# The row maximum subtracted from the attention scores by a TensorE product instead of a VectorE subtraction

### Which function is being tuned?

```python
q, k, v = (qkv[0], qkv[1], qkv[2])
scale = HD ** (-0.5)
attn = jnp.einsum('bhnd,bhmd->bhnm', q, k) * scale
attn = jnp.where(mask[:, None, :, :], attn, -1000000000.0)   # first layer; the second: causal, -inf
attn = jax.nn.softmax(attn, axis=-1)
out = jnp.einsum('bhnm,bhmd->bhnd', attn, v)
...
x = x + gate_msa[:, None, :] * _attention(h, ...)
```

### Which lines change?

The row maximum is written as bfloat16. TensorE multiplies minus the identity (bfloat16) with that maximum, broadcast over 64 columns each, and accumulates the 128 x 512 product onto the scores in their bank. ScalarE's exp reads the bank and writes SBUF, where it worked in place in SBUF before. In TensorE's order the product of unit u+1 stands after the transposes of unit u and before the scores of unit u+2. The scores' matmuls leave the accumulation open, and in the first layer only the first of eight has the start flag. The semaphore for "scores shifted" is now raised by TensorE; a bank is free for new scores once exp has read it, not once VectorE has subtracted.

```diff
--- before.py
+++ after.py
@@ -108,7 +108,8 @@
         self.mv = sb("ln_moments", [P, TG, 2], F32)
         self.ve = sb("ln_var_eps", [P, TG], F32)
         self.rstd = sb("ln_rstd", [P, TG], F32)
-        self.mx = sb("row_max", [P, 2, 2 * HP], F32)
+        self.mx = sb("row_max", [P, 2, 2 * HP], BF16)
+        self.negb = sb("minus_identity_bf16", [P, P], BF16)
         self.rinv = sb("row_sum_inverse", [P, 2, 2 * HP], F32)
         self.psum = ctx.enter_context(nc.psum_tensor("psum", [P, 8, 512], F32))
         self.kb_dram = nc.dram_tensor("key_bias_rows", [SEQS, SEQ], F16, kind="Internal").ap()
@@ -360,6 +361,7 @@
             dve.tensor_reduce(m.parmask[:, :], m.identf[:, :].rearrange("p (a two d) -> p two a d", two=2, d=HD),
                               AX.XY, ALU.add)
             dve.tensor_copy(m.identb[:, :], m.identf[:, :])
+            dve.tensor_scalar(m.negb[:, :], m.identf[:, :], -1.0, None, ALU.mult)
 
             dve.tensor_tensor(m.pick[:, :], m.identf[:, 0:KD], m.identf[:, LO_ROW:LO_ROW + KD], ALU.add)
             dve.wait_ge(s_qb, 32)
@@ -863,14 +865,18 @@
                 if masked and u == 0:
                     act.wait_ge(s_qs, g + 1)
                 act.wait_ge(s_sub, UG * g + u + 1)
+                if positive(UG * g + u - 1):
+                    act.wait_ge(s_tfull, UG * g + u - 1)
                 p = m.scores[:, u % 2, :]
+                ps = m.psum[:, S_BANK[u % 2], :]
                 if not masked:
-                    act.activation(p, p, ACT.Exp, scale=SM_SCALE).then_inc(s_prob, 1)
+                    act.activation(p, ps, ACT.Exp, scale=SM_SCALE).then_inc(s_prob, 1)
                     return
                 v = p.rearrange("p (a s k) -> p a s k", a=HP, s=2)
+                pv = ps.rearrange("p (a s k) -> p a s k", a=HP, s=2)
                 for ab in range(2):
                     seq = 2 * (u // 2) + ab
-                    last = act.activation(v[:, :, ab, :], v[:, :, ab, :], ACT.Exp,
+                    last = act.activation(v[:, :, ab, :], pv[:, :, ab, :], ACT.Exp,
                                           scale=m.gscale[:, parity, seq:seq + 1])
                 last.then_inc(s_prob, 1)
 
@@ -984,7 +990,7 @@
                     pe.wait_ge(s_qdma, N_QD * (g + 1))
                     pe.wait_ge(s_kdma, N_KD * (g + 1))
                 if positive(UG * g + u - 1):
-                    pe.wait_ge(s_sub, UG * g + u - 1)
+                    pe.wait_ge(s_prob, UG * g + u - 1)
                 b = m.psum[:, S_BANK[u % 2], :]
                 if not masked:
                     pe.matmul(b.rearrange("p (a k) -> p a k", k=SEQ), m.identb[:, :],
@@ -998,8 +1004,16 @@
                         c0 = (2 * p + ab) * SEQ
                         last = pe.matmul(b[:, c0:c0 + SEQ], q_st[parity][0:ROWS, pair, seq * P:(seq + 1) * P],
                                          k_st[parity][0:ROWS, pair, seq * SEQ:(seq + 1) * SEQ],
-                                         start=masked, stop=True, skip_group_check=not masked)
+                                         start=(masked and p == 0 and ab == 0), stop=False,
+                                         skip_group_check=True)
                 last.then_inc(s_scores, 1)
+
+            def less_max(g, u):
+
+                pe.wait_ge(s_max, UG * g + u + 1)
+                pe.matmul(m.psum[:, S_BANK[u % 2], :].rearrange("p (a k) -> p a k", k=SEQ), m.negb[:, :],
+                          m.mx[:, u % 2, :].unsqueeze(2).to_broadcast([P, 2 * HP, SEQ]), start=False, stop=True,
+                          skip_group_check=True).then_inc(s_sub, 1)
 
             def probs_t(s, u):
 
@@ -1079,11 +1093,16 @@
                 if (name, g) == ("Q0", 1):
                     for u in range(2):
                         scores(0, u, 0)
+                    for u in range(2):
+                        less_max(0, u)
                 fill(name, g, g, take(lead_work(name, g), last_reader(LEAD[:n], name)))
 
             def body(s):
                 for u in range(UG):
                     probs_t(s, u)
+                    unit = ahead(s, u, 1)
+                    if unit and not (s.first and u == 0):
+                        less_max(*unit[:2])
                     unit = ahead(s, u, 2)
                     if unit:
                         scores(*unit)
@@ -1155,18 +1174,10 @@
             def row_max(g, u):
 
                 dve.wait_ge(s_scores, UG * g + u + 1)
+                if positive(UG * g + u - 1):
+                    dve.wait_ge(s_sub, UG * g + u - 1)
                 ps = m.psum[:, S_BANK[u % 2], :].rearrange("p (a k) -> p a k", k=SEQ)
                 dve.tensor_reduce(m.mx[:, u % 2, :], ps, AX.X, ALU.max).then_inc(s_max, 1)
-
-            def less_max(g, u):
-                n = UG * g + u
-                dve.wait_ge(s_max, n + 1)
-                if positive(n - 1):
-                    dve.wait_ge(s_tfull, n - 1)
-                ps = m.psum[:, S_BANK[u % 2], :].rearrange("p (a k) -> p a k", k=SEQ)
-                dve.tensor_tensor(m.scores[:, u % 2, :].rearrange("p (a k) -> p a k", k=SEQ), ps,
-                                  m.mx[:, u % 2, :].unsqueeze(2).to_broadcast([P, 2 * HP, SEQ]),
-                                  ALU.subtract).then_inc(s_sub, 1)
 
             def head_outputs(u):
 
@@ -1245,7 +1256,6 @@
                     query_scale(0, 0)
                     for u in range(2):
                         row_max(0, u)
-                        less_max(0, u)
                 for c in range(KD):
                     q_lo(g, lead_work(f"Q{c}", g), c)
                 for c in range(KD - g):
@@ -1258,8 +1268,6 @@
                         row_max(*unit[:2])
                     if done:
                         inverse_sums(*done)
-                    if unit:
-                        less_max(*unit[:2])
                     if done:
                         norm(*done)
                     if u == 3 and s.has_next:
```

### Where does the old version spend its time?

One profiled execution on the slowest core, in us unless ns is written; L12 is line 12 of the kernel. 1 busy time (PEld: TensorE's weight loads), 2 busy tenths in 40 slices (PEclk: granted clock), 3 DMA queues, 4 the chain that ended last, 5 costly groups with the idle time before them and its releaser, 6 DMA issues. The chain is left out here.

```text
span 1830.2 us, 38718 instructions
## 1 busy us (share of the span) xinstructions
PE 1539.6 (84%) x12760; PEld 962.3 (53%) x12760; DVE 1489.8 (81%) x3384; ACT 945.8 (52%) x1707; POOL 823.5 (45%) x688
## 2 busy tenths in 40 slices
PE   4277877877776999999976888888888599999998
PEld 3156665655664444445433566666666344444454
DVE  7668888989896888888865899999999677777775
ACT  2167878787784333333214777777777322333332
POOL 5157676777762411111112787777876311111110
PEclk9689999999998999999997999999999799999999
DMA  8233333242431000000004243243343000000001
GB/s 280 50 74 86 77 80 86 70 94 61 104 76 44 4 1 0 0 0 0 0 1 98 63 101 86 69 102 71 85 93 86 24 12 24 23 23 23 23 23 35
DMA packets 89259, 103.00 MB, mean 56 GB/s; under 512 B 17698, under 2 KB 63588, under 8 KB 89188
## 3 DMA queue, kind: packets, MB, share of 16 engines
q1 hardware_dynamic: 89188, 102.09, 22.3%
HBM read 18.13 MB, written 8.40 MB: 14 GB/s over the span
## 5 line engine op out<-in xcount | busy, mean ns | idle before, releaser
L1437 ACT ACTIVATE stacked_qk<-psum,vectors 128x512 f32<-128x512 f32 x256 | 176.1, 688 | 339.0 <-PE psum L1473 337.0
L1473 PE MATMUL psum<-modulated,mlp_w_hi 128*128 128x512 f16 x1024 | 264.5, 381 | 8.3 <-DVE mlp_w_lo L531 8.3
L1486 PE MATMUL psum<-stacked_qk,mlp_w_hi 128*128 128x512 f16 x1024 | 268.0, 379 | 0.0
L1380 POOL TENSOR_TENSOR normed_or_scaled<-normed_or_scaled,modulation 128x512 f32<-128x512 f32 x64 | 65.8, 1049 | 351.0 <-DVE normed_or_scaled L1551 351.0
L798 POOL TENSOR_TENSOR probs_t<-mlp_w_hi,probs_t 128x512 f16<-128x512 f32 x128 | 148.1, 1157 | 160.1 <-ACT probs_t L889 160.1
L798 POOL TENSOR_TENSOR mlp_w_hi<-mlp_w_hi 128x512 f16<-128x512 f32 x128 | 148.3, 1159 | 95.5 <-ACT mlp_w_hi L889 95.3
L1159 DVE TENSOR_REDUCE row_max<-psum 128x8 f32<-128x512 f32 x256 | 174.9, 683 | 15.7 <-PE psum L999 14.5
L1583 DVE TENSOR_TENSOR stacked_qk<-stacked_qk 128x512 f16<-128x512 f32 x256 | 177.3, 693 | 8.8
L1167 DVE TENSOR_TENSOR scores<-psum,row_max 128x512 f32<-128x512 f32 x256 | 176.4, 689 | 1.0
L1010 PE MATMUL psum<-identity_f,scores 128*128 128x128 f32 x1024 | 158.6, 278 | 20.9 <-ACT scores L873 14.4
L882 ACT ACTIVATE mlp_w_hi<-psum 128x512 f32<-128x512 f32 x256 | 153.1, 598 | 43.4 <-PE psum L1010 40.5
(11 more groups left out here) (157 smaller groups left out, 3322.6 us busy)
## 6 DMA issues: line engine op xcount, KB each, us to landing
stacked_qk<-split_qk SPq DMA_DIRECT2D x384, 128.0 KB, 2.3
stacked_qk<-split_qk SPq DMA_DIRECT2D x384, 64.0 KB, 2.0
x_tokens<-in_x SPq DMA_DIRECT2D x4, 2048.0 KB, 9.3
out_x<-x_tokens SPq DMA_DIRECT2D x16, 512.0 KB, 2.9
split_qk<-in_L_cond_ada_w SPq DMA_DIRECT2D x1, 1536.0 KB, 12.5
stacked_qk<-in_L_cond_Wada SPq DMA_DIRECT2D x2, 768.0 KB, 10.2
split_qk<-in_L_cond_fc_w SPq DMA_DIRECT2D x1, 1024.0 KB, 5.5
stacked_qk<-in_L_cond_fc_w SPq DMA_DIRECT2D x1, 1024.0 KB, 4.8
```

The costliest lines, as they stand in the source:

```text
L1437: act.activation(act32[:, b % NG, :], m.psum[:, b % H_BANKS, :], func, bias=m.vcol(bias1, b), scale=1.0 / MLP_SCALE).then_inc(s_act, 1)
L1473: last = pe.matmul(m.psum[:, b % H_BANKS, :], w_1(w, k, b), m.ht[:, s.parity, h, k, :], start=(i == 0), stop=(i == len(terms) - 1))
L1486: last = pe.matmul(m.psum[:, Y_BANK[fo], :], w_2(w, j, fo), hid[:, h, j, :], start=(j == 0 and i == 0), stop=(j == JM - 1 and i == 2))
```

### How fast was the old version?

| | |
|---|---|
| time, median of 3 runs | 1830.51 us (1828.42 to 1833.7) |
| profiled execution, its span | 1830.2 us |
| TensorE busy | 1539.6 us (84%) |
| VectorE busy | 1489.8 us (81%) |
| ScalarE busy | 945.8 us (52%) |
| GpSimd busy | 823.5 us (45%) |
| VectorE row maximum (L1159), 256 of them | 174.9 us, 683 ns each |
| VectorE subtraction (L1167), 256 of them | 176.4 us, 689 ns each |

### Did it help?

The edit saved 0.55% of the run time.

The changed kernel took 1822.86 us (median of 4 runs, 1819.42 to 1823.23), the kernel before 1832.11 us (4 runs, 1828.42 to 1835.86). The ratio is 0.9945, with a 95% interval of 0.9928 to 0.9961: 0.55% faster, 9 us, where 33 us were forecast. The profiled execution had a span of 1821.5 us.

What follows compares the result with a forecast made beforehand. VectorE was taken to bound attention, then TensorE: 200 us stretches shrink to 190.5 (first layer) and 194.5 us (second), saving 21 and 12 us, 33 together, with MLP unchanged. Predicted 1798 us, range 1768 to 1822.

Steps and rivals of the forecast that it cites:

- VectorE limits before the change.: Attention stages: VectorE is the limit, busy 187.34 of 200 us in the second layer, 177.64 in the first.
- The relief: Second layer's attention: dropping the subtraction takes 39.4 us off VectorE, leaving about 148 us of load in 200.
- The price of the product.: TensorE in attention: one more 512-column product per unit, 0.22 us each, 12.5 us for 57 units.
- TensorE then becomes the limit.: Second layer's attention: with the product TensorE has 182 us of work in the 200 us stretch and sets the limit.
- The longest wait that was left: Second layer's attention: TensorE's 9.7 us idle on the values' low half, counted as work VectorE hands over late.
- No new wait of weight.: Attention units: row maximum normally finished about a unit earlier, bank released by an already awaited exp; no weighty new wait.
- The other side: All 256 attention units: product adds 0.22 us plus some 0.1 us waiting, ending near 1840 us; slower by over 0.3%: 0.10.

### Why was the prediction right in direction and wrong in size?

The main cause of the measured outcome: in the attention stages the pace is set by loops of handovers through all engines, each in its program order, and the next loop lay 0.3 us of a 28 us group (eight units) behind VectorE's. The change shortened VectorE's loops and ran into one that holds the first 16.1 us of GpSimd's work in a group, which it does not touch. With two GpSimd instructions a group cut from 1.04 to 0.29 us each, the changed kernel fell from 1822.9 to 1799.6 us and the kernel before only from 1831.4 to 1822.8; the change alone is then worth 23 us, not 9. This is shown for the second layer, where the cut is worth 0.80 us a group in the changed kernel and 0.21 in the kernel before; in the first layer (0.70 and 0.44) GpSimd's share is shown only in part. About half of the 9 us measured, some 4.5 us, comes from something else, fewer falls of TensorE's clock (below). The forecast had no part in that, so this half of the gain is luck.

- **VectorE limits before the change.** Right for the second layer: 94% busy, TensorE waiting for it, and 1.5 us less on GpSimd worth only 0.21 us a group. In the first layer GpSimd shared in it (0.44 us). The relief was put at the subtractions' full length, 8 x 0.69 = 5.5 us a group; VectorE's busy time fell by 4.5 us (26.4 to 21.9 in the second layer), as the instructions had overlapped with their neighbours.
- **The price of the product.** The size was right: 0.21 us each on TensorE, 24.04 to 25.72 us of work a group. Its effect was not: in the steady groups the product is all but free. Without it (and with nothing subtracted) the changed kernel took 1825.1 us, not less than 1822.9; added to the kernel before alone, it changed nothing (1830.4 us, ratio 0.9984 to 1.0003).
- **"TensorE then becomes the limit."** This is the step that failed. The forecast took TensorE's work to set the pace once VectorE was relieved; it built a stretch as TensorE's work plus the idle time left, and guessed that left-over as 12 and 18 us in 200. For the same work it came to 15.4 us in the second layer (2.17 us x 7.09 groups) and 25.7 in the first (3.78 x 6.81). The sum of work and idle time always comes out right, whoever sets the pace: 1.7 us more work and 2.0 us less idle time look as if the product had eaten the gain, and the kernel without the product, with clean groups of 27.93 us beside 27.89, shows that it had not. The idle time was a result of another loop's length, not a reserve to be used up. (Clean groups are those in which TensorE's clock did not fall.)
- **The longest wait that was left** was the one on the values' low half, the second float16 part of the values, which GpSimd makes (9.7 to 9.2 us in 200 in the second layer, 11.4 to 11.5 in the first). That should have warned: its chain ends on GpSimd, which was 75% busy in that stretch but in one unbroken run of 16.1 us out of 28. Serving that wait alone, with GpSimd's half of the values put ahead of its normalisation, made the kernel 19 us slower (1841.6): that stretch of GpSimd's work as a whole took 1.08 us longer, and so did the group (1.07).
- **"No new wait of weight."** Nearly right for the steady groups (in 200 us, 0.5 us at the product and 2.1 us at the transposes, for exp). In the lead of each attention stage, the time before the groups run steadily, it was wrong: the two products stand ahead of the query projection in TensorE's order and wait for the row maxima. The lead grew by 2.2 and 1.3 us. Of the kernel before, VectorE's first maximum and the query split behind it:

```profile
93.33 0.69 DVE L1159 TENSOR_REDUCE row_max<-psum 128x8 f32<-128x512 f32 x1 [4.79 <-PE psum L999]
...
97.78 2.83 DVE L1132 SCALAR_TENSOR_TENSOR split_qk<-psum,head_parity,split_qk 128x512 f16<-128x512 f32 x4 [1.71 <-ACT split_qk L841]
```

and of the changed kernel:

```profile
96.30 1.29 DVE L1180 TENSOR_REDUCE row_max<-psum 128x8 bf16<-128x512 f32 x2 [6.61 <-PE psum L1005]
102.23 2.83 DVE L1151 SCALAR_TENSOR_TENSOR split_qk<-psum,head_parity,split_qk 128x512 f16<-128x512 f32 x4 [4.64 <-ACT split_qk L843]
```

From the one to the other it is 4.45 us before and 5.93 us after, and 4.49 us in the changed kernel without its product; in the second layer 4.87, 6.03 and 4.87. So the product there is the cause. It explains the second layer's 1.3 us whole. In the first, 0.9 of the 2.2 us lie behind the first maximum and are the product's; the other 1.3 lie ahead of it, where no product has run yet and the half-clock stretches fall differently, and their cause is not shown.
- **TensorE's clock** was not in the sum. In the first layer stretches at half clock fell from six to two, each worth about 1.1 us; of the 7.1 us that this stage gained, some 4.5 are theirs and 4.2 (14 groups of 0.3) the clean groups', less 2.2 for the lead, which makes 6.5.
- **The other side**, fixed latencies with the product added to each unit (1840 us), had half a truth: the waits that were left were indeed a chain, but one on which 0.2 us more for each unit did not add up. The chain's piece on TensorE holds two of a group's eight products, 0.43 us, and without them TensorE waited 0.34 us longer for GpSimd there.

### What carries over to other kernels?

When engines work in program order through a ring of buffers, a busy share of 94% names a suspect, and the gain from relieving it is bounded by the next loop, not by the next engine's work. Walk the loop back from a wait until it closes, add up its pieces, and look for engines that are only 75% busy but are so in one unbroken run. To know whether work added to an engine costs anything, take it out or put it in alone; a budget of work plus idle time can't tell.

### What was not expected of the hardware?

Less work on TensorE can cost time: the changed kernel without its product had stretches of a group's length in the second layer that lasted 28.70 us at a granted clock of 0.94, beside clean ones of 27.97; the kernel with the product had none in ten groups, and a dummy product of 0.21 us for each unit of the kernel before took its ten first-layer groups from 0.98 to 1.00. TensorE's wait for the values' low half was longer without the product, 12.7 us in 200 in the second layer against 9.2 with it. Idle time in sum does not tell it: the kernel before had 4.15 us a group in the second layer and no fall. The Trainium skill has a like case in "TensorE: Matmul & The Clock Gate", section "A second HAM failure mode: psum-queue depth-cycling": frequent short idle times between groups of matmuls let the clock swing between its two levels. By that, the trace agrees as to the swings; what sets them off no run here shows.

GpSimd and VectorE slow each other in pairs, and the change moved who pays. Groups by shape, 1050 to 1250 us, of the kernel before (VectorE's cast of the values, GpSimd's multiplication in the normalisation):

```profile
L1153 DVE CAST values<-mlp_w_lo 128x1024 f16<-128x1024 f32 x14 | 16.0, 1142 | 8.4 <-ACT mlp_w_lo L858 5.4 <-PE psum L1029 3.0
...
L777 POOL TENSOR_TENSOR normed_or_scaled<-normed_or_scaled,attn_ln_mean_rstd 128x512 f32<-128x512 f32 x14 | 14.6, 1040 | 2.5 <-POOL normed_or_scaled L774 2.5
```

and of the changed kernel:

```profile
L779 POOL TENSOR_TENSOR normed_or_scaled<-normed_or_scaled,attn_ln_mean_rstd 128x512 f32<-128x512 f32 x15 | 18.6, 1238 | 2.7 <-POOL normed_or_scaled L776 2.7
...
L1172 DVE CAST values<-mlp_w_lo 128x1024 f16<-128x1024 f32 x15 | 14.4, 959 | 16.7 <-ACT mlp_w_lo L860 12.1 <-PE psum L1043 4.6
```

The cast fell from 1142 to 959 ns on average and the multiplication rose from 1040 to 1238 ns; singly, the multiplication beside the cast took 1.43 to 1.51 us, the other one 1.04. With VectorE earlier, the first of a group's two casts now starts first (0.70 us) and GpSimd's instruction, which is on the loop, gets the delay, 0.4 us of a group of 27.9. It is no net loss for the loop: in the kernel before GpSimd then waited 0.71 us for that cast, and from the start of the normalisation to the start of the values' low half it took 2.97 us there and 2.69 us in the changed kernel. The Trainium skill says in "GPSIMD Engine Reference", section "Key points", that GpSimd shares its SBUF interfaces with VectorE and meets contention when VectorE runs in a 2-port mode or reads two SBUF inputs; that these two instructions slow each other agrees with it in part, since the cast reads one SBUF input and no trace shows whether it ran in such a mode. No run here took the collision away alone.
